# Graph attention on 1354 nodes: weighted sum between two pairs of score matmuls, 492 key pairs, 120 added columns

## The edit

There are 492 key pairs and 370 singles instead of 512 and 330; 120 columns are added by matmuls instead of 160, and GpSimd takes 722 columns instead of 682. The single scores go to the second row group, the third part of the scores to the first. On TensorE a tile's order was: first and second part of the scores, adjacency, differences, even scores, single scores, third part, weighted sum. It becomes: adjacency, differences, single scores, weighted sum, third part, even scores, first and second part of the next tile. VectorE takes the single maximum ahead of the pair maximum, and ScalarE copies the finished sums of a head between the differences and the third exponential of one tile earlier.

```diff
--- before.py
+++ after.py
@@ -63,12 +63,12 @@
 BANK = 512
 
 
-PAIRS = 512
+PAIRS = 492
 
 
 POOLW_QUIET = 520
 EDGES = (0, BANK, N - BANK, N)
-ADDED = 160
+ADDED = 120
 LOWEST_ADDED = -60000.0
 ADDED_AT = EDGES[2] - ADDED
 EXP_COLS = [(a, b - a) for a, b in zip(EDGES, EDGES[1:])]
@@ -339,6 +339,11 @@
             g = (h - 1) * TILES + i - 1
             return (1 + g // TILES, g % TILES) if g >= 0 else None
 
+        def tile_behind(h, i):
+
+            g = (h - 1) * TILES + i + 1
+            return (1 + g // TILES, g % TILES) if g < HEADS * TILES else None
+
         def pairs_beside(h, i):
 
             before = tile_before(h, i)
@@ -741,12 +746,12 @@
                         act.wait_ge(tile_summed, sums_before(h - 1) + i + 1)
                     elif i == TILES - 1:
                         act.wait_ge(tile_summed, 1)
-                    if i == (LAG if h < HEADS else LAST_LAG):
-                        copy_sums(h - 1)
                     act.wait_ge(shifted_ready, parts_before(h) + 2 * i + 1)
                     nc.scalar.activation(probs[i][A, 0:EDGES[2]], pair_ps[A, 0:EDGES[2]], ACT.Exp, scale=SCALE).then_inc(exp_done, 1)
                     if after_tile(h, i):
                         relu_diff(*after_tile(h, i))
+                    if i == (LAG if h < HEADS else LAST_LAG) - 1:
+                        copy_sums(h - 1)
                     act.wait_ge(shifted_ready, parts_before(h) + 2 * i + 2)
                     third = third_ps[(h * TILES + i) % 2][A, 0:EXP_COLS[2][1]]
                     nc.scalar.activation(third, third, ACT.Exp, scale=SCALE).then_inc(exp_done, 1)
@@ -1067,13 +1072,13 @@
                     ahead, pairs, before = after_tile(h, i), pairs_beside(h, i), tile_before(h, i)
                     if before:
                         third_product(*before)
+                    if ahead:
+                        single_maximum(*ahead)
                     if pairs:
                         pair_maximum(*pairs)
                         if pairs[1] == TILES - 1:
                             join_parts(pairs[0])
-                    if ahead:
-                        single_maximum(*ahead)
-                    else:
+                    if not ahead:
                         side_product(h, i)
                     if h == HEADS:
 
@@ -1200,7 +1205,8 @@
                 (_, _, single_ps), ago = max_ps(m)
                 if m >= ago:
                     pe.wait_ge(singles_maxed, m - ago + 1)
-                mm(single_ps, max_queries(h, s, GROUPS[0]), k_ops[h % 3][0:MAX_ROWS, 2 * PAIRS:N], start=True, stop=True).then_inc(singles_ready, 1)
+                g = GROUPS[1]
+                mm(single_ps, max_queries(h, s, g), k_ops[h % 3][g:g + MAX_ROWS, 2 * PAIRS:N], start=True, stop=True).then_inc(singles_ready, 1)
 
             def even_scores(h, s):
 
@@ -1223,18 +1229,21 @@
                     pe.wait_ge(vec_probs, weighed_before(h) + t - 1)
                 c0, w = EXP_COLS[c]
                 bank = third_ps[(h * TILES + t) % 2] if c == 2 else t_ps[:, c, :]
-                rows = slice(GROUPS[c > 0], GROUPS[c > 0] + SCORE_ROWS)
+                rows = slice(GROUPS[c == 1], GROUPS[c == 1] + SCORE_ROWS)
                 ins = mm(bank[:, 0:w], k_ops[h % 3][rows, t::TILES], q_ops[h % 3][rows, c0:c0 + w], start=True, stop=c != 1)
-                if c == 1:
-
-                    if h == 1:
-                        pe.wait_ge(ident_half_set, 1)
-                        pe.wait_ge(adj_split, t + 1)
-                    for part in range(2):
-                        ins = mm(bank[:, ADDED_AT - c0:w], ident_half[0:ROWS, :], adj_halves[0:ROWS, t, part * ADDED:(part + 1) * ADDED],
-                                 start=False, stop=part == 1)
-                if c:
+                if c == 2:
                     ins.then_inc(shifted_ready, 1)
+
+            def add_adjacency(h, t):
+
+                if h == 1:
+                    pe.wait_ge(ident_half_set, 1)
+                    pe.wait_ge(adj_split, t + 1)
+                c0, w = EXP_COLS[1]
+                for part in range(2):
+                    ins = mm(t_ps[:, 1, ADDED_AT - c0:w], ident_half[0:ROWS, :], adj_halves[0:ROWS, t, part * ADDED:(part + 1) * ADDED],
+                             start=False, stop=part == 1)
+                ins.then_inc(shifted_ready, 1)
 
             def weighted_sum(h, t):
                 b = h % 2
@@ -1323,20 +1332,21 @@
             for h in range(1, HEADS + 1):
                 for i in range(TILES):
                     ahead, pairs = after_tile(h, i), pairs_beside(h, i)
-                    if h > 1 or i:
-                        shifted_third(h, i, 0)
-                        shifted_third(h, i, 1)
+                    add_adjacency(h, i)
                     if ahead:
                         diff_scores(*ahead)
+                        single_scores(*ahead)
+                    for tile in sums_beside(h, i):
+                        weighted_sum(*tile)
+                    if h == 1 and 1 <= i <= len(EXTRA_TILES):
+                        extra_sum(i - 1)
+                    shifted_third(h, i, 2)
                     if pairs:
                         even_scores(*pairs)
-                    if ahead:
-                        single_scores(*ahead)
-                    shifted_third(h, i, 2)
-                    for tile in sums_beside(h, i):
-                        weighted_sum(*tile)
-                    if h == 1 and 1 <= i < LAG:
-                        extra_sum(i - 1)
+                    following = tile_behind(h, i)
+                    if following:
+                        shifted_third(*following, 0)
+                        shifted_third(*following, 1)
                     if h == HEADS:
 
                         if i == 3:
```

## What the kernel has to compute

```python
def _L1_gnn_ref(x, spatial_encoding, edge_encoding, Wq, Wk, Wv, Wo):   # both encodings are adj
    n, d = x.shape                                                      # 1354, 128
    h = Wq.shape[0] // d                                                # 8
    scale = d ** (-0.5)
    q = (x @ Wq.T).reshape(d, n, h)
    k = (x @ Wk.T).reshape(d, n, h)
    v = (x @ Wv.T).reshape(d, n, h)
    a = jnp.einsum('dnh,dmh->dnm', q, k) * scale
    a = a + spatial_encoding + edge_encoding
    a = jax.nn.softmax(a, axis=2)
    out = jnp.einsum('dnm,dmh->dnh', a, v)
    out = out.reshape(n, h * d)
    return out @ Wo.T

h = jnp.maximum(_layernorm(x, axis=-1), 0.0)
x = x + _L0_gnn_ref(h, adj, L0_gnn_weight, L0_gnn_bias)
h = jnp.maximum(_layernorm(x, axis=-1), 0.0)
x = x + _L1_gnn_ref(h, adj, adj, L1_gnn_Wq, L1_gnn_Wk, L1_gnn_Wv, L1_gnn_Wo)
```

## Where the time went without the edit

| | before |
|---|---|
| time, median of 3 runs | 436.83 us (436.7 to 436.85) |
| profiled execution: time, span of the slowest core | 436.72 us, 434.8 us |
| PE busy | 412.8 us (95%), 3165 instructions |
| DVE busy | 373.3 us (86%) |
| ACT busy | 376.9 us (87%) |
| POOL busy | 335.2 us (77%) |
| weighted sum, L1250 | 133.3 us busy |
| exponential of columns 0 to 842, L747 | x176, 154.2 us busy |
| adjacency product on POOL, L564 | x176, 286.6 us busy |

### One profiled run, no edit

The page is one execution under the profiler, slowest core; times in us unless marked ns, Lnnn a source line. Parts: engine busy times, 40 slices in busy tenths (PEclk is TensorE's granted clock), DMA queues, the critical chain, the costliest instruction groups (busy, mean ns, idle before and its releaser), DMA issues.

```text
span 434.8 us, 9491 instructions; the slowest of 8 cores (432.1 to 434.8 us)
## 1 busy us (share of the span) xinstructions
PE 412.8 (95%) x3165; PEld 150.1 (35%) x3165; DVE 373.3 (86%) x1102; ACT 376.9 (87%) x627; POOL 335.2 (77%) x281
## 2 busy tenths in 40 slices
PE   6979987699999999999999999999999999999995
PEld 3655822233332333333233323333333233333343
DVE  4897798779999999999999999999989899997873
ACT  2746897579999999999999999999999999997751
POOL 5031588769888988898889888888989898887760
PEclk9999996579999999999999999999999999999998
DMA  6997338100101101010101010101010101001100
GB/s 175 285 338 280 72 89 178 47 6 11 38 20 25 29 18 36 13 35 11 38 12 37 9 38 12 35 11 42 7 44 2 45 10 38 1 10 40 34 2 8
DMA packets 25159, 23.75 MB, mean 55 GB/s; under 512 B 18681, under 2 KB 21795, under 8 KB 24600
## 3 DMA queue, kind: packets, MB, share of 16 engines
q1 hardware_dynamic: 25112, 23.16, 19.8%
HBM read 19.55 MB, written 3.51 MB: 53 GB/s over the span
## 4 chain that ended last, share of the span: by engine, by line
PE 81%; DVE 7%; SPq 5%; DMA 3%; ACT 2%; issue 1%; DVEq 0%; ACTq 0%
PE o_ps L1250 27%; PE t_ps L1227 14%; PE s_ps L1195 13%; PE t_ps L1234 12%; PE s_ps L1203 5%; PE s_ps L1227 2%; PE s_ps L1111 2%; SPq L424 2%; SPq L385 1%; DMA x_rows<-in_x 1%; PE s_ps L1144 1%; DVE o_rows L1021 1%; PE s_ps L1212 1%; PE t_ps L1296 1%; ACT ring L747 1%
## 5 line engine op out<-in xcount | busy, mean ns | idle before, releaser
L564 POOL TENSOR_TENSOR ring<-ring,adj_sb 124x682 f32<-124x682 f32 (+1 forms) x176 | 286.6, 1629 | 50.0 <-ACT ring L747 47.8
L747 ACT ACTIVATE ring<-t_ps 124x842 f32<-124x842 f32 x176 | 154.2, 876 | 16.8 <-PE t_ps L1234 12.1
L1250 PE MATMUL o_ps<-ring,v_sb 124*9 124x339 f32 (+4 forms) x1408 | 133.3, 450 | 0.9 <-DVE ring L1009 0.8
L988 DVE CUSTOM_DVE_ANT_0 diff<-s_ps,diff 128x512 f32<-128x512 f32 x171 | 117.2, 686 | 2.4 <-issue 2.4
L1227 PE MATMUL t_ps<-q_ops,k_ops 64*128 64x512 f16 (+1 forms) x440 | 109.9, 390 | 0.4 <-ACT ring L747 0.2
L687 ACT ACTIVATE diff<-s_ps 128x512 f32<-128x512 f32 x171 | 102.5, 599 | 4.2 <-PE s_ps L1195 3.2
L978 DVE TENSOR_REDUCE part_max<-s_ps 128x1 f32<-128x330 f32 x171 | 84.7, 495 | 0.9 <-PE s_ps L1203 0.8
L1212 PE MATMUL s_ps<-k_ops,q_ops 63*128 63x512 f16 x171 | 76.9, 450 | 0.9 <-DVE part_max L988 0.5
L1195 PE MATMUL s_ps<-pair_ops,q_ops 63*128 63x512 f16 x171 | 74.8, 437 | 1.0 <-ACT diff L687 1.0
L1009 DVE TENSOR_TENSOR ring<-s_ps,adj_sb 124x512 f32<-124x512 f32 x88 | 60.8, 691 | 13.4 <-ACT s_ps L752 12.4
L1009 DVE TENSOR_TENSOR ring<-t_ps,adj_sb 124x512 f32<-124x512 f32 x88 | 60.7, 689 | 12.7 <-ACT t_ps L752 11.6
(11 more groups left out here) (210 smaller groups left out, 350.2 us busy)
## 6 DMA issues: line engine op xcount, KB each, us to landing
adj_sb<-in_adj_t SPq DMA_DIRECT2D x2, 2708.0 KB, 23.9
k_ops<-k_split SPq DMA_DIRECT2D x68, 42.3 KB, 1.9
q_ops<-q_split SPq DMA_DIRECT2D x32, 84.6 KB, 2.4
adj_sb<-in_adj_t SPq DMA_DIRECT2D x1, 2031.0 KB, 33.6
ring<-in_wqk SPq DMA_DIRECT2D x1, 1024.0 KB, 11.4
ring<-in_adj_mine SPq DMA_DIRECT2D x1, 1001.0 KB, 11.2
v_sb<-v_rows SPq DMA_DIRECT2D x17, 47.6 KB
o_cols<-o_sb SPq DMA_DIRECT2D x45, 11.9 KB
```

What stands on the lines that cost most here:

```text
L564: tt(probs[t][A, cols], probs[t][A, cols], adj[A, t, cols], ALU.mult).then_inc(pool_probs, 1)
L747: nc.scalar.activation(probs[i][A, 0:EDGES[2]], pair_ps[A, 0:EDGES[2]], ACT.Exp, scale=SCALE).then_inc(exp_done, 1)
L988: nc.vector.tensor_tensor_reduce(out=d, in0=max_ps(m)[0][1], in1=d, scale=1.0, scalar=LOWEST, op0=ALU.add, op1=ALU.max, accum_out=part_max ...
L1250: ins = mm(o_ps[32 * c:32 * c + VROW, at:at + w], v_sb[b][0:ROWS, t * VROW:(t + 1) * VROW], probs[t][0:ROWS, c0:c0 + w], start=t == 0, sto ...
```

## Measured

Run time went down by 2.5%.

The changed kernel takes 426.05 us (424.5 to 426.65, 4 runs) against 436.84 us before: a ratio of 0.9749, 95% interval 0.9729 to 0.977, so 10.8 us less. The profiled execution took 425.91 us, its slowest core has a span of 423.9 us.

A forecast was written before the change was run, and what follows sets the result against it. TensorE was taken to bound the kernel: 33 ns from added columns and 8 ns from a pair, together 0.04 us a tile, 7 us over some 170 tiles; less 0.3 us lead, some 6 us, so 430.8 us, range 428.6 to 435.5.

The forecast's parts named there:

- TensorE bounds the kernel, and the others have room: All head stages: TensorE has no idle time, the others leave gaps; GpSimd's product at 1.69 to 1.74 us stays under 1.84.
- 80 added columns less are 33 ns a tile: Adjacency matmuls on TensorE: the two added matmuls lose 80 columns, about 33 ns of their 0.25 us a tile.
- The doubt that weight loads would hold them up: Shorter adjacency matmuls might be bound by their weight loads, 97 ns each; less gain, then 433 us.
- Three pairs of score matmuls before and after, so only their widest columns count: Score matmuls on TensorE: three side-by-side pairs stay, set by 512, 512 and 512 columns before, 512, 512 and 492 afterwards.
- 20 pair columns less are 8 ns: One pair of score matmuls goes from 512 to 492 columns; at full clock these 20 columns give 8 ns a tile.
- The late third scores might bind ScalarE and VectorE, above all where sums are copied: Strongest way to slower: exponential, third product and pair maximum in one loop; at 1.91 us a tile, 441 us.
- The lead loses 0.3 us: In the lead, where VectorE works alone, 16 tiles lose 0.3 us.

The follow-up runs named there:

- new order alone: Changed kernel with 512 pairs and 160 added columns as before, so only order and row groups differ from the kernel before: 432.44 us, ratio 0.9887.

## Afterwards

### Why the prediction was wrong

The direction was right and the size was not: 430.8 us with a low end of 428.6 was predicted, 426.05 was measured, and 10.8 us came off where some 6 were forecast.

On TensorE a tile has four steps, measured here as medians from start to start: the two adjacency matmuls, a lone pair of score matmuls between two kinds of full-height matmuls, the weighted sum, and two pairs of score matmuls in a row. A head is 11 tiles; a few of its tiles are longer than the others, the steady ones.

- **TensorE bounds the kernel, and the others have room.** Right. At 722 columns GpSimd's product takes 1733 ns (1.69 to 1.74 us was the estimate). TensorE is busy for the whole of 200 to 300 us before and after, and each change of its matmuls moved the steady tile by what its own step changed, within 2 ns. ScalarE is busy 99.8 of these 100 us after the change, so little is left there.
- **80 added columns less are 33 ns a tile.** Right: the step over the two adjacency matmuls went from 0.245 to 0.212 us. The doubt that weight loads would hold them up was unfounded. With this part alone in the old order the kernel took 433.16 us, 4.0 us less; over a quarter of what the steady tiles gained was lost again, once a head. In the new order the loss is not there.
- **Three pairs of score matmuls before and after, so only their widest columns count.** This is the step that failed. It put the value of the whole rearrangement at 8 ns a tile, for 20 columns less in one pair, and that of the order itself at nothing. With the order and row groups changed alone, at old sizes, the kernel took 432.44 us, 4.9 us less. Two pairs in a row behave not as two pairs in step but as two queues, one for each row group (the half of the array's rows that a matmul of 64 rows uses), and the longer queue sets the time. The even scores read every second column, and take 440 ns in the profile where the differences of the same width take 426; read without the stride they took 426 too. Before, they stood in the longer queue (512 and 512 columns against 512 and 330), now in the shorter one, and the two pairs went from 0.594 to 0.574 us. Putting them back into the longer queue, with the order kept, brought 0.594 back and made the kernel 2.6 us slower (17 ns a tile over a head); leaving them in the longer queue of the old order but without the stride gave 0.577. Had the pairs run in step, the slow matmul would have cost the same in either queue.
- **The rest of the order's gain.** 2.0 us by the ratio stayed with the even scores in the long queue, 1.5 us of it between the first and the last copy of sums. The lone pair accounts for 2 ns a tile, 0.4 us: 0.356 us for 512 and 330 columns ahead of the weighted sum, 0.358 ahead of the adjacency matmuls. Nearly all that is left stands in the waits that come once a head: what a head takes beyond 11 steady tiles is 0.04 us there and was 0.12 before, 1.2 us in 15 heads. Which of the moves (TensorE's order, VectorE's single maximum first, the copy's place) removes them was not isolated.
- **20 pair columns less are 8 ns.** Right: 0.348 us against 0.356 for the lone pair in the new order, 8 ns, and nothing in the two pairs in a row, where the even scores are in the shorter queue. Both sizes together brought 6.0 us in the new order by the ratios, what the prediction had for the whole change.
- **The late third scores might bind ScalarE and VectorE, above all where sums are copied.** It came only in small: ScalarE's wait for the third scores is 0.03 us a tile, and TensorE's tile beside the copy of a head's sums is 0.11 us longer than the others, but a head takes 0.10 us more than 11 steady tiles where it took 0.12. Yet the copy is no side matter. The weighted sum now stands 0.35 us behind the differences instead of 0.59, and with the copy put back to its old place it had to wait for it, 0.72 us behind them once a head: 430.38 us, about 4 us slower than the whole change. The prediction did not name this need.
- **The lead loses 0.3 us.** Not seen and not excluded: the lead differs by almost 3 us from core to core of one run.

The main cause of the measured outcome: TensorE sets the time of some 170 tiles, and 11 tiles fell from 20.84 to 20.15 us, 63 ns each. By the steps of a tile, 33 ns are the 80 added columns, 20 the two pairs in a row (all of it the strided even scores that left the longer queue), and 10 the lone pair (8 of them its 20 columns).

By the Trainium skill's page "TensorE: Matmul & The Clock Gate", Part 3, The mechanism, matmuls of different row groups start some 4 ns apart and run beside each other; here the two of a pair start 3 ns apart in the mean, so the trace agrees.

### What to carry to other kernels

Try counting matmuls in row groups as one queue per group, from one full-height matmul to the next, with the measured length of each matmul, and put the slower one (here the strided one) in the shorter queue. Where TensorE sets the time of every tile, even 14 ns in one matmul show up in the steady tile (15 to 20 ns here), while the gain of the whole kernel can be smaller, as waits that come once a head take some back. When a consumer is moved forward, look for the rare waits in front of it too: here once in 11 tiles, worth some 4 us.

### What the runs showed of the hardware

A float16 moving operand (the one that streams through the array) read at every second column, 4 bytes apart, makes a matmul of 512 columns 14 ns longer: 440 against 426 ns, and 431 against 418 at 492 columns. The lengths are modelled, but the starts say the same: without the stride the two pairs took 0.577 us in place of 0.594. Groups of the changed kernel with the copy in its old place, 100 to 380 us, even scores and differences:

```profile
L1218 PE MATMUL s_ps<-k_ops,q_ops 63*128 63x492 f16 x151 | 65.1, 431 | 0.0
L1200 PE MATMUL s_ps<-pair_ops,q_ops 63*128 63x492 f16 x152 | 63.5, 418 | 0.0
```

The Trainium skill's page "SBUF — State Buffer", section "Door 1: The DMA port swizzle", holds that bf16, of the same two bytes, may be strided by up to 8 elements for free; this case shows a small price for float16 already at 2, and the measurement decides.

Of two 64-row matmuls of 512 columns in the same row group, the second started 0.27 us after the first (third part to first part, new order alone: 200.22 to 200.49 us). A pair of 512 and 330 columns took 0.36 us to a full-height matmul (0.356 and 0.358). Why the second is longer was not looked into.
